# A graph and attention layer on one core: the weight and edge preparation reordered, and two tiles of the second convolution

## The edit

In the first block the tensor engine makes the variance row ahead of the Wv Wo product and the two bias rows behind the maxima, right before the code transposes. The vector engine takes the Wv Wo blocks one by one as they come, with the moments of the first two x tiles between them (their loads are issued earlier). Edge coding has fewer vector passes: one broadcast subtraction in place of 15, three casts moved to ACT, and its last two passes run behind other steps. ACT copies transposed codes two tables at a time, and splits off Wv Wo's high part. In the second block the moments of tile t+2 stand behind the normalising of t+1, and the split of the Wq Wk^T product into parts goes in quarters between the tiles. The block no longer ends with a wait for its stores; the vector engine waits for them in the next block. In the second convolution tile 0 is evicted before its mixing, and tile 29 is mixed before tile 28 is evicted. GpSimd's addition for tile 29 moves along.

```diff
+        def moments(dve, t):
+            b = t % 2
+            dve.wait_ge(norm_x[t % XR], t // XR * 16 + 16)
+            dve.bn_stats(stats[:, b], xin[t % XR]).then_inc(norm_moments, 1)
+            dve.wait_ge(norm_moments, t * 2 + 1)
+            dve.bn_aggr(xaggr[:, t], stats[:, b]).then_inc(norm_moments, 1)
+            dve.wait_ge(norm_moments, t * 2 + 2)
+            dve.tensor_scalar(veps[:, b:b + 1], xaggr[:, t, 1:2], EPS, None, ALU.add).then_inc(norm_var, 1)
+
+        def root_of_variance(pool, t):
+            pool.wait_ge(norm_var, t + 1)
+            pool.tensor_tensor(xrstd[:, t:t + 1], veps[:, t % 2:t % 2 + 1], half[:, 0:1], ALU.pow).then_inc(norm_rstd, 1)
...
+                sp.wait_ge(prep_found, 2)
+                for b in range(2):
+                    sp.dma_start(xin[b], x_t[b]).then_inc(norm_x[b], 16)
                 for r, name in ((B1, "b1"), (G1, "g1"), (BE1, "be1"), (B2, "b2"), (G2, "g2"), (BE2, "be2")):
...
                 sp.wait_ge(prep_turned, NJ)
-                for b in range(XR):
+                for b in range(2, XR):
                     sp.dma_start(xin[b], x_t[b]).then_inc(norm_x[b], 16)
...
+                pe.wait_ge(weights_diag, 2)
+                pe.wait_ge(weights_out, K)
+                for k in range(K):
+                    ins = pe.matmul(ps[:, 0, k * P:(k + 1) * P], onesq, vardiag[:, k], start=True, stop=True)
+                ins.then_inc(weights_made, 1)
...
-                for j in range(NJ):
-                    if j >= 2:
-                        pe.wait_ge(prep_kept, j - 1)
-                    rows_of = slice(j * P // G, (j + 1) * P // G)
-                    pe.transpose(ps[:, j % 2, 0:PW], t_code[:, rows_of].rearrange("p r e -> p (r e)"), ident[0:PW, 0:PW])
-                    pe.transpose(ps[:, j % 2, P:P + PW], t_low[:, rows_of].rearrange("p r e -> p (r e)"),
-                                 ident[0:PW, 0:PW]).then_inc(prep_turned, 1)
                 pe.wait_ge(weights_max, 1)
                 pe.transpose(ps[0:8, 7, 0:P], wide[:], ident[:]).then_inc(weights_all, 1)
                 pe.wait_ge(weights_max, 2)
                 pe.matmul(ps[:, 7, P:P + 8], onesq[0:8], maxima[0:8], start=True, stop=True).then_inc(weights_all, 1)
+                for i in range(K):
+                    ins = pe.matmul(ps[:, 1, :], rep[BK][:, i], wt[:, WQ, i, :], start=(i == 0), stop=(i == K - 1))
+                ins.then_inc(weights_made, 1)
+                for i in range(K):
+                    ins = pe.matmul(ps[:, 2, :], rep[BV][:, i], wraw[:, WO, i, :], start=(i == 0), stop=(i == K - 1))
+                ins.then_inc(weights_made, 1)
+
+                pe.wait_ge(weights_out, K + 2)
+                pe.wait_ge(prep_coded, 1)
+                pe.wait_ge(prep_cast, 3)
+                for j in range(NJ):
+                    pair, half_of = divmod(j, 2)
+                    if pair >= 2:
+                        pe.wait_ge(prep_kept, pair - 1)
+                    rows_of = slice(j * P // G, (j + 1) * P // G)
+                    at = half_of * 2 * P
+                    pe.transpose(ps[:, pair % 2, at:at + PW], t_code[:, rows_of].rearrange("p r e -> p (r e)"), ident[0:PW, 0:PW])
+                    pe.transpose(ps[:, pair % 2, at + P:at + P + PW], t_low[:, rows_of].rearrange("p r e -> p (r e)"),
+                                 ident[0:PW, 0:PW]).then_inc(prep_turned, 1)
...
+                act.wait_ge(prep_gathered, 16 * QW + 16)
+                act.copy(t_dst.bitcast(F32), t_dst).then_inc(prep_cast, 1)
+                act.wait_ge(prep_found, 3)
+                act.copy(t_code, t_code.bitcast(I32)).then_inc(prep_cast, 1)
+                act.wait_ge(prep_found, 4)
+                act.copy(t_low, t_src).then_inc(prep_cast, 1)
+
+                def keep_codes(pair):
+                    n = min(2, NJ - pair * 2)
+                    act.wait_ge(prep_turned, pair * 2 + n)
+                    act.copy(codelow[:, :, 0].rearrange("p v (w g) -> p g v w", g=QW)[:, pair * 2:pair * 2 + n],
+                             ps[:, pair % 2, 0:n * 2 * P].rearrange("p (g v n) -> p g v n", g=n, v=2)[:, :, :, 0:PW]
+                             ).then_inc(prep_kept, 1)
+
+                PAIRS = (NJ + 1) // 2
                 act.wait_ge(weights_scales, 1)
-                for parts, raw, s in ((w12parts, wraw[:, W1], S_W1), (mparts, mraw, S_M)):
-                    act.activation(parts[:, 0], raw, ACT.Copy, scale=c(s)).then_inc(weights_high, 1)
+                act.activation(wvoparts[:, 0], wvoraw, ACT.Copy, scale=c(S_WVO)).then_inc(weights_high, 1)
+                act.activation(w12parts[:, 0], wraw[:, W1], ACT.Copy, scale=c(S_W1)).then_inc(weights_high, 1)
+                for pair in range(PAIRS):
+                    keep_codes(pair)
...
+                dve.wait_ge(mixrows_loaded, 16 * 4)
+                dve.wait_ge(weights_made, K + 1)
+                link(dve.tensor_tensor(scale_row, mixrows[:, SCALE], ps[:, 0, :], ALU.mult))
+                link(dve.tensor_tensor(mixrows[:, BO], mixrows[:, BO], mixrows[:, MEAN], ALU.subtract))
+                link(dve.tensor_tensor(mixrows[:, BO], mixrows[:, BO], scale_row, ALU.mult))
+                dve.tensor_tensor(rows[:, MIXC], mixrows[:, BO], mixrows[:, BIAS], ALU.add)
+
+                def wvo_block(a):
+                    dve.wait_ge(weights_made, K + 2 + a)
+                    link(dve.tensor_tensor(wvoraw[:, a, :], ps[:, 4 + a, :], scale_row, ALU.mult))
+                    dve.tensor_reduce(mx[:, 0, a:a + 1], wvoraw[:, a, :], AX.X, ALU.max, apply_absolute_value=True)
+
+                wvo_block(0)
+                for t in range(2):
+                    moments(dve, t)
+                wvo_block(1)
+                assert WIN == 2
                 dst_f = t_dst.bitcast(F32)
                 dve.wait_ge(prep_gathered, 16 * QW + 16)
-                link(dve.tensor_scalar(t_code.bitcast(I32), t_src, 7, None, ALU.logical_shift_right))
-                link(dve.tensor_scalar(t_src, t_src, P - 1, None, ALU.bitwise_and))
-                link(dve.tensor_copy(t_code, t_code.bitcast(I32)))
-                link(dve.tensor_copy(dst_f, t_dst))
-                for g in range(QW):
-                    js = slice(g * SUBS, (g + 1) * SUBS)
-                    ins = dve.tensor_scalar(dst_f[:, js], dst_f[:, js], thr[0:PW, g:g + 1], None, ALU.subtract)
-                link(ins)
-                link(dve.tensor_scalar(t_far, dst_f, 0.0, float(WIN - 1), ALU.max, ALU.min))
-                link(dve.scalar_tensor_tensor(out=t_code, in0=t_code, scalar=float(WIN), in1=dst_f,
-                                              op0=ALU.mult, op1=ALU.add))
-                link(dve.tensor_tensor(t_far, dst_f, t_far, ALU.subtract))
-                link(dve.scalar_tensor_tensor(out=t_code, in0=t_far, scalar=FAR, in1=t_code,
-                                              op0=ALU.mult, op1=ALU.add))
-                dve.tensor_copy(t_low, t_src).then_inc(prep_coded, 1)
-                dve.wait_ge(mixrows_loaded, 16 * 4)
-
-                dve.wait_ge(weights_made, 2 * K + 1)
-                link(dve.tensor_tensor(mixrows[:, SCALE], mixrows[:, SCALE], ps[:, 0, :], ALU.mult))
-                dve.wait_ge(weights_made, 2 * K + 2)
-                link(dve.tensor_copy(wqbkrow, ps[:, 1, :]))
-                dve.sem_inc(weights_out, 2)
-                link(dve.tensor_tensor(mixrows[:, BO], mixrows[:, BO], mixrows[:, MEAN], ALU.subtract))
-                link(dve.tensor_tensor(mixrows[:, BO], mixrows[:, BO], mixrows[:, SCALE], ALU.mult))
-                link(dve.tensor_tensor(rows[:, MIXC], mixrows[:, BO], mixrows[:, BIAS], ALU.add))
-                for a in range(K):
-                    ins = dve.tensor_tensor(wvoraw[:, a, :], ps[:, 4 + a, :], mixrows[:, SCALE], ALU.mult)
-                link(ins)
-                dve.wait_ge(weights_made, 2 * K + 3)
-                link(dve.tensor_tensor(bvorow, ps[:, 2, :], mixrows[:, SCALE], ALU.mult))
-                dve.wait_ge(weights_made, 2 * K + 4)
-                link(dve.tensor_copy(cg[:, 0, :], ps[:, 3, 0:K]))
-                link(dve.tensor_copy(c(BQBK), ps[:, 3, K:K + 1]))
-
+                dve.tensor_scalar(t_code.bitcast(I32), t_src, 7 - (WIN - 1), ~(WIN - 1), ALU.logical_shift_right, ALU.bitwise_and
+                                  ).then_inc(prep_found, 1)
+                wvo_block(2)
+                dve.wait_ge(prep_found, 3)
+                dve.tensor_scalar(t_src, t_src, P - 1, None, ALU.bitwise_and).then_inc(prep_found, 1)
+                dve.wait_ge(prep_cast, 1)
+                dst_of = dst_f.rearrange("p (g s) e -> p g s e", g=QW)
+                first_of = thr[0:PW, :].unsqueeze(2).unsqueeze(3).broadcast_to([PW, QW, SUBS, G])
+                link(dve.tensor_tensor(dst_of, dst_of, first_of, ALU.subtract))
+                wvo_block(3)
                 dve.wait_ge(rows_loaded, 16 * 6)
                 largest(A_G1, rows[:, G1])
```

(140 more changed lines are left out.)

## The program it belongs to

```
xn  = layernorm(x)                                   # x is 3750 x 512, f32
h   = gelu(layernorm(gcn(xn, W1, b1)) * g1 + be1)    # gcn: x @ W, degree-normalised sum over 123,750 edges
gnn = gelu(layernorm(gcn(h, W2, b2)) * g2 + be2 + xn)
q, k, v = xn @ Wq + bq, xn @ Wk + bk, xn @ Wv + bv
att = softmax(q @ k.T); att /= 1e-9 + att.sum(axis=0)
mix = relu(batchnorm((v * att.sum(axis=0)[:, None]) @ Wo + bo)) + xn
x   = x + gnn + mix
out = x + fp8_matmul(layernorm(x), Wffn)             # operands rounded to fp8 values
```

## Where the time went without the edit

| what | value |
|---|---|
| median of three runs | 1919.33 us (1917.85 to 1919.39) |
| profiled execution, its own time | 1918.67 us |
| its span in the profile | 1916.9 us |
| PE busy | 1834.0 us (96%) |
| DVE busy | 1359.4 us (71%) |
| ACT busy | 806.7 us (42%) |
| POOL busy | 576.3 us (30%) |
| store mix_dram<-regionZ, issue to landing | 2.7 us |
| load regionZ<-mix_dram, issue to landing | 3.0 us |

### Profiler output for the unedited kernel

How to read it: one execution, slowest core, us unless ns; L and a number is a source line. 1 busy time by engine, 2 the same in 40 slices (tenths; PEclk the granted TensorE clock), 3 DMA queues, 4 the chain that set the end, 5 groups by cost and what they waited for, 6 DMA issues and landing times. The chain is left out here.

```text
span 1916.9 us, 35068 instructions
## 1 busy us (share of the span) xinstructions
PE 1834.0 (96%) x11930; PEld 952.7 (50%) x11935; DVE 1359.4 (71%) x3614; ACT 806.7 (42%) x2133; POOL 576.3 (30%) x714
## 2 busy tenths in 40 slices
PE   7699999999999999999999999999999999999945
PEld 4455555555555555554544444444454444444422
DVE  5897899999999999997244333333333888778888
ACT  2334788888888888885211111111110000000037
POOL 4022455555555555561000000000001222222223
PEclk9699999999999999999899999999999999999979
DMA  7153011111111111111012111111112444443339
GB/s 253 44 173 114 23 43 46 51 51 44 42 43 43 43 42 43 43 43 65 19 65 64 64 67 67 66 62 62 62 62 90 144 140 140 146 148 128 136 46 131
DMA packets 57018, 151.40 MB, mean 79 GB/s; under 512 B 15809, under 2 KB 16065, under 8 KB 56882
## 3 DMA queue, kind: packets, MB, share of 16 engines
q1 hardware_dynamic: 35682, 110.41, 16.3%
q10 hardware_dynamic: 16416, 29.89, 4.9%
q0 software_dynamic: 4784, 9.34, 3.3%
HBM read 97.04 MB, written 52.58 MB: 78 GB/s over the span
## 5 line engine op out<-in xcount | busy, mean ns | idle before, releaser
L1039 PE MATMUL ps<-regionA,regionZ 128*128 128x512 f16 (+1 forms) x2880 | 607.9, 361 | 2.5 <-DVE regionZ L1541 1.9
L1387 POOL TENSOR_SCALAR regionB<-col,regionB 128x128 f16<-128x128 f16 x469 | 353.2, 764 | 270.2 <-PE ps L1049 255.5
L1039 PEld LDWEIGHTS ps<-regionA,regionZ 128*128 128x128 f16 x2880 | 257.9, 98 | 252.4 <-issue 1.6
L896 PE MATMUL ps<-regionA,regionZ 128*128 128x512 f16 x1682 | 370.3, 380 | 2.1 <-DVE regionZ L1766 2.1
L896 PE MATMUL ps<-regionB,regionZ 128*128 128x512 f16 x1682 | 367.8, 379 | 0.0
L896 PEld LDWEIGHTS ps<-regionA,regionZ 128*128 128x128 f16 x1682 | 164.8, 98 | 201.6 <-DVE regionZ L1766 2.6
L896 PEld LDWEIGHTS ps<-regionB,regionZ 128*128 128x128 f16 x1682 | 164.6, 98 | 192.4
L1520 DVE TENSOR_SCALAR regionB<-col,regionB 128x128 f16<-128x128 f16 x938 | 217.2, 272 | 0.0
L1690 DVE SCALAR_TENSOR_TENSOR regionZ<-ps,f_z,rows 128x512 f32<-128x512 f32 x30 | 22.5, 751 | 273.3 <-PE ps L910 264.2
L1256 ACT CAST regionB<-ps 128x240 f16<-128x240 f32 x469 | 166.9, 356 | 100.9 <-PE ps L1049 98.6
L1517 DVE TENSOR_TENSOR regionB<-col,regionB 128x240 f16<-128x240 f16 x469 | 197.4, 421 | 0.3 <-issue 0.3
(11 more groups left out here) (261 smaller groups left out, 2057.0 us busy)
## 6 DMA issues: line engine op xcount, KB each, us to landing
regionZ<-counts_dram SPq DMA_DIRECT2D x59, 960.0 KB, 4.7
counts_dram<-regionB SPq DMA_DIRECT2D x30, 928.0 KB, 3.7
regionZ<-in_x ACTq DMA_DIRECT2D x56, 256.0 KB, 2.7
mix_dram<-regionZ SPq DMA_DIRECT2D x30, 256.0 KB, 2.7
regionZ<-mix_dram ACTq DMA_DIRECT2D x30, 256.0 KB, 3.0
out<-regionZ ACTq DMA_DIRECT2D x28, 256.0 KB, 2.1
out<-regionZ POOLq DMA_DIRECT2D x28, 256.0 KB, 4.9
regionA<-in_W SPq DMA_DIRECT2D x3, 1024.0 KB, 14.2
```

Source lines behind the costliest of these rows:

```text
L896: ins = pe.matmul(ps[:, b, :], cbuf[:, b, i, :], y[:, i, h, :], start=(i == 0 and h == 0), stop=False)
L1039: ins = pe.matmul(ps[:, 2 + g % SB, 0:n], gparts[:, b, l, k, :], xparts[:, r, k, a:a + n], start=(k == 0 and l == 0 and r == 0), stop=(k = ...
L1387: ins = pool.tensor_scalar(lowhot[:, u % RING, q], col16[:, 0:P], column(low, t, u, q), None, ALU.is_equal)
```

## Timing with the edit

The edit saved 0.63% of the run time.

The kernel after takes 1906.29 us (median of four runs, 1903.87 to 1909.24), against 1918.59 us before (four runs, 1917.14 to 1919.39): 12.3 us less, a ratio of 0.9937 with a 95% interval of 0.992 to 0.9955. The profiled execution of after took 1907.54 us with a span of 1905.8 us, which is 11.1 us less than the span before.

A forecast was written before the change was run, and what follows sets the result against it. Bounds: vector engine's edge coding, scales and splits first; tensor and vector nearly alike in the second block; tensor in the second convolution. Terms -7 + 1 - 2.3 - 3.5 + 0.5 = -11.3 gave 1908 us, 8 in 10 between 1902 and 1914.

The forecast's parts named there:

- The first block: First block: filled waits, less vector work and earlier scales bring tile 0's normalising from 84.42 to near 77 us, -7 us.
- The clock of the bias rows: First block: the tensor clock, 0.50 in this stretch before, was counted on being low for part of the bias rows only.
- The quarter splits: Second block: four quarters of the 2.34 us split stand in a vector stream with little slack, +1 us.
- The dropped wait for the stores: End of the second block: the next block starts without waiting for the store, -2.3 us.
- The early eviction in the second convolution: Second convolution, tile 2: without the wait for the eviction, -2.1 us of wait and -1.4 us on its first seven matmuls.
- first half: Second convolution: tile 2's 2.12 us wait for the eviction behind the mixing goes, -2.1 us.
- The clock half: Second convolution: tile 2's first seven matmuls, 3.11 us or about twice the usual, lose their slowness with the wait, -1.4 us.
- The last tile's mixing ahead of tile 28's eviction: End of second convolution: mixing tile 29 first waits for its load and lays tile 28's gelu bare, +0.5 us.

## Looking back

### Why the prediction was right, and where a step of it missed

The main cause of the 12.3 us is the first block: a shorter chain of vector work, with the scales early enough that the splits run beside the code transposes. From the start of the Wq Wk product to the normalising of tile 0 the block took 64.84 us before and 55.40 us after. With the maxima and scales put back behind the code transposes alone, this stretch took 61.62 us and the kernel 1912.96 us, against 1906.29; with the coding passes back on the vector engine, 57.50 us; with the first two tiles' moments back in the second block, 57.39 us. Put back alone, the order of the scales is thus worth 6.2 us, the coding passes 2.1 us and the filled waits 2.0 us. Not put back was the copying of the transposed codes in pairs; the transposes took 10.1 us before and 6.6 us after, at a clock of 0.50 before and near 1.00 after, and the shares of the two stay open.

- **The direction, the time and the place.** The forecast was 1908 us, by a shorter vector chain in the first block. Measured were 1906.29 us, from that place. That the sum came so near is in part luck. Against the profiled pair, which is 11.1 us apart where the forecast was 11.3, the first block gained 3.44 us more than forecast, while the second block (1.99), the dropped wait (0.55) and the start of the second convolution (1.45) together gave 3.99 us less.
- **The first block was put at -7 us and brought 10.4.** The mechanism held, the code transposes setting the end too: the vector engine was done at 69.06 us, and the scalar engine's last copy of codes at 73.52 us. The size was too small. The transposes started at 66.08 us instead of the 67 assumed, took 6.6 us instead of 8, and the two x loads behind them, issued from 72.73 us on, ran beside that last copy instead of adding a microsecond. A further 1.00 us is an earlier start of the whole product chain in this pair of executions; executions with the same first block differ by as much.
- **The clock of the bias rows.** It was expected low for part of them. It was: the first bias row took 6.29 us and the second 3.60 us, matmuls of the same number and size, and from 60 to 72 us the clock was 0.93. The timeline of the kernel after:

```profile
56.51 6.29 PE L429 MATMUL ps<-regionB,regionA 128*128 128x512 f32 x8
62.64 3.60 PE L432 MATMUL ps<-regionA,regionB 128*128 128x512 f32 x8
```

  A higher clock alone does not give the gain: with the scales put back behind the code transposes it was 0.99 in that stretch and the kernel was still 6.7 us slower. But it does set part of the block's end. In an execution with the same first block, whose first bias row took 5.34 us, tile 0 came 53.75 us from the product's start instead of 55.40.
- **The quarter splits were put at +1 us and cost 2.1.** This term was mis-sized. It assumed that more than half of the 2.34 us split falls into slack, and nearly none did. In the timeline the quarter stands between two passes that now start 1.26 us apart instead of 0.74. The first quarter delayed no product copy, because the tensor engine still had earlier tiles to work off; each of the other three made one tile 3.58 us long, and between them the vector engine set the pace, 3.07 us a tile instead of the tensor engine's 3.03. With the split made whole at the end, the first and the last product copy stood 87.58 us apart instead of 89.68, and the kernel took 1901.51 us. At the end the split had been free, because the tensor engine still had two tiles to multiply. The rest of the 3.0 us that the second block lost is 0.25 us for the new order of moments and normalising and 0.64 us ahead of the first product copy, a stretch that varied by 0.85 us between executions of one order.

The timeline of the kernel after shows one quarter between the low part of tile 6 and the normalising of tile 8:

```profile
97.03 0.68 DVE L652 SCALAR_TENSOR_TENSOR regionA<-ps,regionA 128x512 f16<-128x512 f32 x1
97.63 0.74 DVE L668 SCALAR_TENSOR_TENSOR mparts<-regionB,sc,mparts 128x512 f16<-128x512 f32 x1
98.29 0.54 DVE L641 TENSOR_SCALAR regionZ<-regionZ,xaggr,xrstd 128x512 f32<-128x512 f32 x1
```

- **The dropped wait for the stores** was put at -2.3 us; the gap between the last copy and the next block went from 3.00 to 1.25 us, -1.75. It was not put back by itself.
- **The early eviction in the second convolution was put at -3.5 us: 2.1 of wait and 1.4 of clock.** It brought 2.05. This step failed in its first half: behind the eviction stood another wait that ended almost as late. The last 64 KB of tile 2's counts are asked for only when tile 0 is done, and they land 4.8 us later, with 1,024 KB of x and mix asked for just before them, so the tensor engine waited 1.76 us instead of 2.12. With the eviction early this wait follows the load: over six executions it was 0.77 us where the load took 3.9 us and 1.99 us where it took 5.1. The trace of before showed it: the same load was issued at 1471.78 us there and took 4.7 us, so it landed at about 1476.5 us, and tile 2 started at 1477.11. The clock half held, 1.69 us (12.69 us for the 58 matmuls instead of 14.38), but not safely: with the coding passes put back on the vector engine the eviction was early too, the wait was 1.99 us, and the matmuls took 14.38 us again. With tile 0 mixed before its eviction again, and nothing else changed, the wait was 1.98 us, the matmuls took 14.38 us and tile 2 ended 1.9 us later.
- **The last tile's mixing ahead of tile 28's eviction** was put at +0.5 us. Tile 29 was evicted 0.61 us later, counted from the end of tile 2. The mixing waits 1.48 us for its load, and tile 28's sum waits 0.70 us for the gelu, which used to run beside the mixing. This was not tried by itself.
- **Nothing was forecast for attention and the first convolution**, and 0.85 us was gained there. Their first 96 matmuls took 5.52 us instead of 6.97, but 7.15 us in two other kernels (the scales put back behind the transposes, and the first moments put back in the second block) whose wait at this place was the same 1.98 us. What decides it stays open.

### What to carry to other kernels

Before a side task is cut up and spread over a loop, look where its whole form stood: behind the last tile, with the tensor engine still multiplying, it cost nothing, and in the stream of an engine with hardly any slack 2.1 of its 2.34 us showed. When a wait is to be removed, find the time at which the next thing that the same instruction needs is ready; only the difference is gained. A scale that many later steps need should be ready before a long transposing stretch, so that the steps run beside it.

### What the runs showed of the hardware

At one place the clock went with a few tenths of a microsecond of wait. At the start of tile 2 in the second convolution, five executions with waits of 0.77 to 1.76 us kept the granted clock at 1.00, and the three with 1.98, 1.99 and 2.12 us were followed by a stretch at 0.50, that is at 1.2 GHz, with 14.38 us for 58 matmuls instead of 12.69. All stood behind the same work. There a saving of 0.2 to 0.4 us in a wait came with a gain of 1.9 to 2.05 us. The length of the wait does not decide alone: at the start of the attention block one and the same wait of 1.98 us was followed by 96 matmuls in 5.52 us in some executions and in 7.15 us in others.

Back-to-back matmuls of 512 columns started every 0.216 us in tile 2 of the kernel after (58 from 1466.70 to 1479.23 us). The Trainium skill, TensorE: Matmul & The Clock Gate, section "Wait — 56ns, not 53.3ns?", gives 215.7 ns at 2.4 GHz and 426.7 ns at 1.2 GHz; by those figures the trace agrees at the upper level. In the kernel before, the seven matmuls at the start of tile 2 took 3.11 us, 0.44 us each up to the end of the last, which is near the figure for the lower one.

The vector engine's own order changed the length of its loop a little, although the passes were the same: 3.07 us a tile with the moments behind the normalising, 2.94 us with them ahead of it. With the split made whole at the end this cost only 0.25 us over the block: the tensor engine, with 3.03 us a tile, set the pace as long as it had earlier tiles to work off, and only in the last tiles did it wait for the vector engine.
